# Routing and experts placed inside the second attention's phase, and constants loaded two transfers per unit

## What was changed

- The experts' phase is dissolved into the second attention's. VectorE issues one routing step behind each of its attention jobs; TensorE gets one more job in unit 0 for the counts; GpSimd scatters in 8 turns of 4 between the negations of units 4 to 8 and gathers in 8 turns of 4 later.
- All 8 experts' products stand in one piece between units 8 and 9 (`middle` is 9).
- The factor's product and the mask's copy, each one instruction over 4096 elements a partition, become four instructions each.
- `constants.load` is called once a unit, at the unit's end: five tables in unit 0, then two transfers in each later one.

```diff
             unit of the first attention, SyncE:
                 rows(s, 1, TURNS * u + number("turn", 1, first, last) + 1)
                 if not last:
                     rows(1 - s, 0, TURNS * u + number("turn", 0, first) + 1)
+                constants.load(sp, u)
...
             rows(0, 0, 1)
-            constants.load(sp)
...
+        if turn == 0:
+            (the five transfers of tables)
+            return
+        loads = (the 22 other transfers)
+        for dst, src in loads[2 * turn - 2:2 * turn]:
             sp.dma_start(dst, src).then_inc(self.s_weights, 16)
...
             second attention, plan of the jobs:
+            if first and pair == HALF + 1:
+                jobs.append((pair, "count", 0))
...
             GpSimd:
+            routing.clear(pool)
             for v in range(UNITS - 1):
-                negate(2 * v + 2, 0, job_base(v) + id_of("next", HT - 1) + 1)
-                negate(2 * v + 3, 1, job_base(v + 1) + id_of("max", 2 * HT - 1) + 1)
-            beside(pool)
+                for half in range(2):
+                    negate(2 * v + 2 + half, half, done)
+                    if middle - 5 <= v < middle - 1:
+                        routing.scatter(pool, 2 * (v - middle + 5) + half)
+                    if middle <= v < middle + 4:
+                        experts.gather(pool, 2 * (v - middle) + half)
+            experts.gathered(pool)
...
             SyncE:
+            routing.load(sp)
+            for u in range(1, UNITS - 1):
+                if u == middle:
+                    routing.scattered(sp)
+                    experts.loads(sp)
+                unit(u, u % 2)
...
             TensorE:
+            for u in range(1, UNITS):
+                if u == middle:
+                    pe.wait_ge(s_jobdone, job_base(u) + 1)
+                    pe.wait_ge(s_exp, STEPS * u)
+                    experts.products(pe)
+                unit(u, u % 2, last=(u == UNITS - 1))
...
             ScalarE:
+                if u == middle:
+                    experts.activations(act)
...
             VectorE, after each job of a unit:
+                    next(steps, None)
...
+                if u == middle:
+                    experts.sums(dve)
...
     def products(self, pe):
         chunk_turns(pe, ((1, hidden), (2, turn_tokens), (0, output)))
+        pe.wait_ge(s["eo"], EXPERTS)
...
-        phase(experts_phase, identf, logits, ...)
-        phase(paired_attention, identb, identf, qk1, v1, O1, lambda pool: gather_answers(...))
+        phase(second)
```

More of the change, by code:

```diff
@@ L472, in split_attention, with paired_attention @@
     arena.at = mark
-def paired_attention(nc, sem, arena, bank, identb, identf, qk_rows, v_rows, out_rows, beside):
+def paired_attention(nc, sem, arena, bank, identb, identf, qk_rows, v_rows, out_rows, routing, experts, middle):
     name, heads, hd = "B", 2, 32
@@ L501, in plan @@
                 jobs.append((pair, *extra[pair]))
-        return [(pair, n + first, kind, which) for n, (pair, kind, which) in enumerate(jobs)]
+            if first and pair == HALF + 1:
+                jobs.append((pair, "count", 0))
+        return [(pair, n + 1, kind, which) for n, (pair, kind, which) in enumerate(jobs)]
     def id_of(kind, which, first=False, last=False):
@@ L611, in _ @@
             for v in range(UNITS - 1):
-                negate(2 * v + 2, 0, job_base(v) + id_of("next", HT - 1) + 1)
-                negate(2 * v + 3, 1, job_base(v + 1) + id_of("max", 2 * HT - 1) + 1)
-            beside(pool)
+                for half in range(2):
+                    done = job_base(v + half) + id_of("max" if half else "next", 2 * HT - 1 if half else HT - 1) + 1
+                    negate(2 * v + 2 + half, half, done)
[4 more added lines that the diff above has]
+            experts.gathered(pool)
         @block.sync
@@ L632, in _ @@
             unit(0, 0)
-            for i in range(UNITS // 2 - 1):
-                unit(2 * i + 1, 1)
-                unit(2 * i + 2, 0)
+            routing.load(sp)
[4 more added lines that the diff above has]
+                unit(u, u % 2)
         @block.tensor
@@ L719, in unit @@
                             outputs(u - which, which, (base, n))
+                        elif kind == "count":
+                            slot_free(pe, base, n)
+                            routing.count(pe, wide(n)).then_inc(s_job, 1)
                     if pair >= 2:
@@ L736, in _ @@
             unit(0, 0, first=True)
[L737 to L740, removed]
+            for u in range(1, UNITS):
[4 more added lines that the diff above has]
+                unit(u, u % 2, last=(u == UNITS - 1))
             for g in range(GROUPS - 2, GROUPS):
                 values(UNITS - 1, 1, g, False)
-            outputs(UNITS - 1, 1, (job_base(UNITS - 1), len(plan(False, True))))
+            outputs(UNITS - 1, 1, (job_base(UNITS - 1), len(plan(False, True)) + 1))
         @block.scalar
@@ L766, in _ @@
             unit(0, first=True)
[L767 to L770, removed]
+            routing.exps(act)
+            for u in range(1, UNITS):
+                if u == middle:
+                    experts.activations(act)
+                unit(u, second=(u == 1))
             outputs(UNITS - 1, 1, True)
@@ L795, in outputs @@
                     rd.unsqueeze(3).broadcast_to([P, CT, heads, hd]), ALU.mult).then_inc(s_jobdone, 1)
+            steps = routing.ranks(dve)
             def unit(u, s, first=False, last=False):
+                nonlocal steps
                 base = job_base(u)
@@ L804, in unit @@
                         rows(s if which else 1 - s, which, n)
-                    else:
-                        outputs(u - which, which, n)
+                    elif kind == "out":
+                        outputs(u - which, which, n)
+                    else:
+                        routing.counted(dve, wide(n)).then_inc(s_jobdone, 1)
+                        dve.wait_ge(s_jobdone, base + n + 1)
+                        steps = routing.places(dve)
+                    next(steps, None)
             n = 0
@@ L817, in _ @@
             unit(0, 0, first=True)
[L818 to L825, removed]
+            for u in range(1, UNITS):
+                if u == middle:
+                    experts.sums(dve)
+                unit(u, u % 2, last=(u == UNITS - 1))
+            n = len(plan(False, True)) + 1
             dve.wait_ge(s_job, job_base(UNITS - 1) + n + 1)
@@ L1714, in __init__, with load @@
         self.s_tables, self.s_weights, self.s_ready = sem("k_tables"), sem("k_weights"), sem("k_ready")
-    def load(self, sp):
+    def load(self, sp, turn):
         t = self.t
[L1719 to L1736, removed]
@@ new lines, in load @@
+        if turn == 0:
+            for dst, src in ((self.raw, t["xpos"]), (self.mask_f, t["masks"]),
+                             (self.mask_t[0:DH], t["masks"][DH:P]), (self.mask_t[DH:P], t["masks"][0:DH]),
+                             (self.scales, t["qk_scales"].rearrange("l p x w d -> p l x w d"))):
+                sp.dma_start(dst, src).then_inc(self.s_tables, 16)
+            return
+        loads = ((self.wqkv, t["wqkv"].rearrange("l p (w n) -> p l w n", w=3)),
+                 (self.wo, t["wo"].rearrange("l (c p) n -> p l c n", p=P)),
+                 (self.w1, t["w1"].rearrange("l p (w n) -> p l w n", w=2)),
+                 *((self.w2[0:self.size[k], :, k, :], t["w2"][:, HB * k:HB * k + self.size[k], :].rearrange("l r n -> r l n"))
+                   for k in range(BLOCKS)),
+                 (self.b1[0:HB], t["b1"].rearrange("l r w k -> r l w k")),
+                 (self.b2, t["b2"].rearrange("l p n -> p l n")),
+                 (self.ln, t["ln_gb"].rearrange("l p n -> p l n")),
+                 (self.w_out, t["w_out"]), (self.b_out, t["b_out"]),
+                 (self.wq, t["l1_wq"].rearrange("p (c n) -> p c n", c=2)), (self.wkd, t["l1_wkd"]),
+                 (self.wku[0:64], t["l1_wku"].rearrange("p (c n) -> p c n", c=2)), (self.wvu[0:64], t["l1_wvu"]),
+                 (self.wsw, t["l1_wsw"]), (self.bsw, t["l1_bsw"]),
+                 (self.wo1, t["l1_wo"].rearrange("(c p) n -> p c n", p=P)), (self.iota8, t["iota8"]),
+                 (self.token, t["token"]), (self.first_k, t["first_k"]), (self.ones, t["ones"]))
@@ L2286, in gather_answers, with __init__, load, clear @@
-def gather_answers(nc, pool, answers, fetch, got, s_gather):
-    for t in range(TILES):
-        nc.gpsimd.indirect_dma_start(got[:, t, :], None, answers,
-                                     bass.IndirectOffsetOnAxis(ap=fetch[:, t:t + 1], axis=0)).then_inc(s_gather, 16)
-    pool.wait_ge(s_gather, 16 * TILES)
+class Routing:
+    def __init__(self, nc, sem, arena, constants, logits, xn_dram, slots, xs, fetch, kept):
+        self.nc, self.k, self.logits, self.xn, self.slots = nc, constants, logits, xn_dram, slots
+        self.xs, self.fetch, self.kept = xs, fetch, kept
+        shape = (TILES, EXPERTS)
```

(258 more changed lines are left out.)

200 lines of the change are left out of this document (removed).

## What the kernel has to compute

```python
xn = _layernorm(x)                                   # layer 0
x = x + _L0_attn_ref(xn, ...) * _silu(_L0_ffn_ref(xn, ...))
xn = _layernorm(x)                                   # layer 1: 4 x 1024 tokens of 128
s = _L1_attn_ref(xn, ...)                            # 8 heads of 32, softmax over 1024 keys
routes = argmax(softmax(xn @ W_sw + b_sw))           # the switch
pos_tok = cumsum(onehot(routes))[token, routes] - 1
keep = pos_tok < 512
xs = xn * (pmax / pmax)
buf[routes, pos_tok] = xs                            # scatter
h = gelu(buf @ W1 + b1); answers = h @ W2 + b2       # 8 experts
final = where(keep, answers[routes, pos_tok], xs)    # gather
return x + s * _silu(final)
```

## Baseline

| | before |
|---|---|
| time, median of 3 runs | 2594.48 us (2589.91 to 2595.09) |
| the profiled execution: time, span | 2598.33 us, 2596.0 us |
| TensorE matmul busy | 2225.7 us (86%) |
| VectorE busy | 1621.1 us (62%) |
| ScalarE busy | 1466.3 us (56%) |
| GpSimd busy | 744.4 us (29%) |
| VectorE's maxima of the second attention (L782), x256 | 312.9 us busy, 1224 ns each, 288.2 us idle ahead of them |
| GB/s of the DMA engines, over the span | 64 |

### One profiled run, no edit

How to read it: one execution, slowest core, us unless ns; L and a number is a source line. 1 busy time by engine, 2 the same in 40 slices (tenths; PEclk the granted TensorE clock), 3 DMA queues, 4 the chain that set the end, 5 groups by cost and what they waited for, 6 DMA issues and landing times. The chain is left out here.

```text
span 2596.0 us, 51001 instructions
## 1 busy us (share of the span) xinstructions
PE 2225.7 (86%) x19444; PEld 1010.7 (39%) x19444; DVE 1621.1 (62%) x2374; ACT 1466.3 (56%) x2939; POOL 744.4 (29%) x888
## 2 busy tenths in 40 slices
PE   4458999999998999977999977760979999999995
PEld 2202222222222677744677745430622223222224
DVE  5467999999993877745777744432045555555532
ACT  1217999999997677732677732430424444444442
POOL 2200011010001888812888822004001001011035
PEclk9758999999999999989999989885969999999997
DMA  4531101101100222222222222672421111111113
GB/s 134 178 112 48 43 22 43 42 23 43 41 24 5 57 57 56 56 55 58 54 56 57 55 52 77 185 224 73 122 53 49 31 43 49 34 40 49 36 27 84
DMA packets 202739, 165.43 MB, mean 64 GB/s; under 512 B 55495, under 2 KB 173185, under 8 KB 202369
## 3 DMA queue, kind: packets, MB, share of 16 engines
q1 hardware_dynamic: 196537, 153.91, 21.9%
q0 software_dynamic: 2048, 4.20, 0.7%
q10 hardware_dynamic: 3912, 4.07, 0.6%
HBM read 89.87 MB, written 54.53 MB: 56 GB/s over the span
## 5 line engine op out<-in xcount | busy, mean ns | idle before, releaser
L437 DVE TENSOR_REDUCE arena<-banks 128x1 f32<-128x1024 f32 x512 | 589.7, 1215 | 56.8 <-PE banks L290 55.9
L386 ACT ACTIVATE arena<-banks 128x512 f32<-128x512 f32 x1024 | 552.6, 599 | 63.3 <-PE banks L313 54.2
L782 DVE TENSOR_REDUCE arena<-banks 128x1 f32<-128x1024 f32 x256 | 312.9, 1224 | 288.2 <-PE banks L644 288.2
L759 ACT ACTIVATE arena<-banks 128x512 f32<-128x512 f32 x512 | 277.9, 595 | 354.1 <-PE banks L680 354.1
L290 PE MATMUL banks<-arena 48*128 48x512 bf16 x1024 | 324.3, 397 | 59.2 <-DMA arena<-qk 31.1
L325 PE MATMUL banks<-arena 128*32 128x256 f32 x4096 | 328.9, 393 | 13.3 <-ACT arena L402 13.3
L313 PE MATMUL banks<-arena 51*128 51x512 bf16 x1024 | 317.7, 386 | 3.6 <-DMA arena<-arena 3.1
L644 PE MATMUL banks<-arena 32*128 32x512 f32 x1024 | 297.2, 670 | 14.4 <-DMA arena<-qk 12.5
L673 PE MATMUL banks<-arena 32*128 32x512 f32 x1024 | 300.7, 647 | 0.0
L690 PE MATMUL banks<-arena 128*64 128x512 f32 x1024 | 276.7, 619 | 0.0
L1257 POOL TENSOR_TENSOR arena<-arena 128x16 f32<-128x16 f32 x64 | 186.3, 2911 | 51.9 <-DVE arena L1462 50.7
(11 more groups left out here) (222 smaller groups left out, 3510.2 us busy)
## 6 DMA issues: line engine op xcount, KB each, us to landing
arena<-arena SPq DMA_DIRECT2D x128, 132.0 KB, 2.5
v<-arena SPq DMA_DIRECT2D x64, 256.0 KB, 3.4
arena<-v SPq DMA_DIRECT2D x32, 512.0 KB
arena<-qk SPq DMA_DIRECT2D x62, 256.0 KB
qk<-arena SPq DMA_DIRECT2D x64, 128.0 KB, 2.4
stream<-arena SPq DMA_DIRECT2D x24, 256.0 KB, 2.3
arena<-qk SPq DMA_DIRECT2D x62, 96.0 KB
arena<-in_L_attn_x SPq DMA_DIRECT2D x16, 256.0 KB, 4.0
```

What stands on the lines that cost most here:

```text
L386: nc.scalar.activation(probs[:, which % RING, :], stbank(e), ACT.Exp, scale=scale).then_inc(s_exp, 1)
L437: nc.vector.tensor_reduce(rowmax[half][:, at:at + 1], wide(k), AX.X, ALU.max).then_inc(s_jobdone, 1)
L759: nc.scalar.activation(probs[:, n % RING, :], stbank(n), ACT.Exp, scale=scale).then_inc(s_exp, 1)
L782: nc.vector.tensor_reduce(rowmax[half][:, h, t:t + 1], wide(n), AX.X, ALU.max).then_inc(s_jobdone, 1)
```

## Forecast, written ahead of the run

Where the change acts, the prediction took the kernel as bound by waiting, not by an engine. Its terms, 142 - 68 - 4 + 24 + 10 = 104 us, took 2594.5 to about 2491 us, between 2476 and 2509 us.

## On the chip

New time over old: 0.9637, so faster.

The kernel after takes 2498.9 us (median of 4 runs, 2492.72 to 2503.93), the kernel before 2592.97 us over the same comparison (4 runs, 2589.91 to 2595.09). The ratio is 0.9637, with a 95% interval from 0.9611 to 0.9663: faster by 3.6%, 94 us in the medians.

The account below looks back on a forecast made before the run.

Parts of the forecast that it names:

- The experts' phase leaves the path, 142 us: Between the middle phase and the second attention: about 142 us leave the path as a phase of their own.
- The products stay on it, 68 us: Expert products between two second-attention units: 66.7 us, less 2 to 3 for warm TensorE, plus 4 for refilling and table loads.
- Routing on VectorE costs 4 us: Second attention: most routing steps are shorter than VectorE's idle 1.1 us a job; with the count's products 4 us allowed.
- TensorE's wait of 23.3 us in the first attention goes, 24 us: Unit 0: with the constants later, the wait for values queued behind them goes, and an earlier warm clock saves 1 us.
- The gather outlasts the attention, and done earlier it saves 10 us: Ahead of the final phase: VectorE idles 15.6 us, GpSimd 5.7, because of the gather; gathered earlier, it saves 10 us.
- The way to the other side that the prediction named: Second attention: indirect transfers hold up negations by 81 us, routing steps delay maxima by 30; about 2602 us; chance slower 0.03.

## Review

### Why the prediction was right, and which of its steps was wrong

The main cause of the measured gain is that work which ran alone now runs beside the second attention. In the kernel before, the experts' own phase took 143 us, of which some 76 us were routing, scatter, landings and a barrier, with TensorE busy for some 2 us of them. In the kernel after, 145.6 us are gone between the middle phase and the second attention, and the experts' products put 64.3 us back on the path. With only the experts inside the attention, and the constants ordered as before, the kernel took 2506.5 us, 0.9652 of the kernel before, where the full change takes 2498.9 us, 0.9637. With the scatter alone put in one piece ahead of the products, so that it is exposed again, the kernel took 2540.4 us, and TensorE waited 38.0 us for it.

The total was forecast at 2491 us and is 2498.9 us, inside the range of 2476 to 2509 us, but not because every term held:

- *The experts' phase leaves the path, 142 us.* Right: from the middle phase's last work to the second attention's first transfer it is 145.6 us less.
- *The products stay on it, 68 us.* Right in kind, 64.3 us measured. TensorE comes to them at a granted clock of 1.00, the upper of its two levels, and keeps it; in the kernel before they began at 0.50, the lower. Emptying and refilling its work cost less than the 4 us allowed: TensorE stands still for 0.2 us ahead of the products and 0.8 us behind.
- *Routing on VectorE costs 4 us.* It costs nothing that can be seen: 290.8 us against 291.0 us over fifteen half units of the second attention. One step behind each job fitted into the 1.1 us in which VectorE waited for TensorE. The four pieces of the factor's product, 1.22 to 1.26 us each, are longer than that: an output among them came about 1 us late, and the next one had made it up. That the two job buffers between the engines take up such a delay is argued from the program, not shown.
- *TensorE's wait of 23.3 us in the first attention goes, 24 us.* This is the step that failed. That wait did go, but 22.0 us came back as stops of TensorE in units 1 to 4, 12.8 us of waiting and the rest in the work behind the stops, part of it at half speed, so that the first attention ended only 4.5 us earlier. The prediction looked at where the constants left the queue and not at where they entered it again: directly ahead of loads that are needed a quarter of a unit later. With each unit's constants ordered some 20 us earlier in the queue, and nothing else changed, the stops were gone, the first attention ended 28.5 us earlier than in the kernel before, and the kernel took 2477.2 us.
- *The gather outlasts the attention, and done earlier it saves 10 us.* The mechanism was right, the size too small: the time from the attention's last work to the final phase fell by 14.3 us, and with the gather alone put back behind the attention it was 17.5 us longer again. The 5.7 us between GpSimd's last issue and the final phase were taken for the barrier; with the gather done early only 1.3 us are left there, so they were mostly the last transfers' landing.

The way to the other side that the prediction named, 64 indirect transfers and the routing steps holding up the second attention by 111 us, did not come about: its half units keep their 19.3 and 19.5 us beside scatter and gather. The 30 us that it set for the routing steps stand in no row; in the kernel before, VectorE was busy with them for 18.3 us.

The wait in the first attention was missed by some 20 us in one direction, and the four other terms by about 4 us each in the other. That the sum came near the account of the traces (104 us forecast, 101.6 us found, 94 us in the medians) is luck: these misses nearly cancel.

### What to carry to other kernels

This one kernel shows it, and others have to be measured. A stretch in which every engine waits for a small chain was worth nearly its whole length once the chain had room beside work that is bound elsewhere, and single steps between the jobs of an engine that waits for another anyway cost nothing that can be seen. A bulk transfer in a queue must be placed by what stands behind it: look for the load with the nearest deadline, and put the bulk right behind the last one that is urgent, not ahead of the next. When a wait is moved, follow the transfers that caused it to their new place before its gain is counted.

### What was not expected of the hardware

Short stops of TensorE cost nearly twice their length. In the kernel after, TensorE stopped four times in the first attention, once in each of units 1 to 4, for loads that stood behind the constants. Even the stop of 1.3 us in unit 3 was followed by 3 us at a granted clock of 0.50 (313.15 to 316.1 us), in which matmuls of 512 columns took 0.56 to 0.63 us instead of 0.39 us, and the four stops of 12.8 us lengthened the attention by 22.0 us. The Trainium skill's page "TensorE: Matmul & The Clock Gate", Part 1, says that the half clock is TensorE's idle state; the trace agrees, with a granted clock of 0.50 where TensorE did nothing, from 2120 to 2140 us with the scatter put in one piece ahead of the products, and for some 6 us of work behind the stop of 4.5 us.

GpSimd issued the scatter's indirect transfers hardly slower beside the running attention than alone: each 1.26 us alone, and, but for one of 1.53 us, each 1.26 to 1.30 us within the groups of four beside it (32.1 us and 31.2 us busy for 32 of them). VectorE's maxima took 1224 ns in both kernels.
